# Node units spread two per three ticks under the first gathers, and their output rows early in VectorE's tick

### Which function is being tuned?

```python
h = relu(layernorm(x))
agg = segment_sum(relu(h[src]), dst, N)
x = x + relu(relu((h + agg) @ W1 + b1) @ W2 + b2)      # first layer
h = relu(layernorm(x))
deg = segment_sum(ones, dst, N); dinv = where(deg > 0, deg ** -0.5, 0)
norm = dinv[src] * dinv[dst] * edge_weight
Q, K, V = relu(h @ Wq + bq), h @ Wk + bk, h @ Wv + bv   # as 8 heads of 8
hidden = V * hopwise[0]
for hop in range(3):
    # hop 0: messages norm * outer(relu(K[src] + edge_attr), V[src]);
    # later hops: norm * M[src]
    M = segment_sum(messages, dst, N)
    H = einsum(Q, M); H = H / max(1, norm of H per head)
    hidden = hidden + hopwise[hop + 1] * H
out = x + hidden
```

### What was edited?

Four things. (1) `DENSE_TICKS` starts 32 units at two ticks of every three from 2 to 48, and the other 17 at 51, 53, 55, 57 and then every third tick to 97, save one longer or shorter step; before, 24 started by tick 48 and 25 after. (2) VectorE's output rows (L1171) and x1 (L1176) of a unit move from the end of its tick to the start, ahead of the normalised rows. The second statistics get columns of their own (`HT:E1`), since a tick can now hold both; the ring of x rows has 5 buffers for 4, loads are issued 3 ticks ahead for 4, and the second transposes of the early units have a PSUM bank of their own. (3) The write of the table's two extra columns, one DMA at tick 12, is cut into 28 of 7 slots, one per tick from 12 on. (4) In hop 0 ScalarE writes the values ahead of the queries, and VectorE's outer products stand ahead of its checks of the gathered rows; the slot indices are computed one tick later.

```diff
-RX = 4
+RX = 5
+R1 = 4
+E1, E2 = 2 * HT, 2 * HT + EH
+COLS = 2 * HT + 2 * EH
-DENSE_TICKS = [2 * k for k in range(1, DU + 1)]
+DENSE_TICKS = [t for t in range(2, B0 + 1) if t % 3 != 1]
+for t in range(B0 + 2, C0):
+    if t - DENSE_TICKS[-1] >= (2 if t < B0 + 10 else 3) and (t - 5 <= B0 or t - 5 not in DENSE_TICKS):
+        DENSE_TICKS.append(t)
+DENSE_TICKS = DENSE_TICKS[0:DU]
+TAIL = 7
+TAIL_AT = {12 + i: i * TAIL for i in range(T // TAIL)}
...
+        def turn2_bank(m):
+            return bank[7] if DENSE_TICKS[m] <= B0 else ptd
+        LATE = len([t for t in DENSE_TICKS if t <= B0])
... sync
-                m = DENSE_AT.get(g + 4)
+                m = DENSE_AT.get(g + 3)
-                if g == 12:
+                if g in TAIL_AT:
+                    c = slice(TAIL_AT[g], TAIL_AT[g] + TAIL)
                     sync.wait_ge(tail_set, 2)
-                    sync.dma_start(by_slot(d_tab)[:, :, D:TW], tail[:, :, :]).then_inc(tail_kept, 16)
+                    sync.dma_start(by_slot(d_tab)[:, c, D:TW], tail[:, c, :]).then_inc(tail_kept, 16)
... scalar: hop 0
                     own.add(ins)
+                    own.sync()
+                    act.activation(kvz[u % 3][:, :, D:2 * D], parts[:, :, 1, :], ACT.Copy).then_inc(v_done, 1)
                     act.wait_ge(q_mm, u + 1)
...
-                    own.sync()
-                    act.activation(kvz[u % 3][:, :, D:2 * D], parts[:, :, 1, :], ACT.Copy).then_inc(v_done, 1)
... tensor: the second transposes
                     ten.wait_ge(h1_d, m + 1)
-                    turn_dense(2, h1d[m % 2], turned2_d)
+                    if m == 0:
+                        ten.wait_ge(prep_v, 3)
+                    if m >= LATE:
+                        wait(ten, copied1_d, len([t for t in DENSE_TICKS if t + 1 < g]))
+                    wait(ten, copied2_d, m)
+                    turn_dense(turn2_bank(m), h1d[m % 2], turned2_d)
... vector: now ahead of the normalised rows of a tick, and gone from its end
+                m = DENSE_AT.get(g - 8)
+                if m is not None:
+                    vec.wait_ge(mm3_d, m + 1)
+                    wait(vec, out_kept[m % 2], landed(m - 2, m % 2, 2))
+                    vec.tensor_tensor(flat(rd[m % 2][:, :, :]), pvd[:, :], flat(x1d[m % R1][:, 0, :, :]), ALU.add).then_inc(res_d, 1)
+                m = DENSE_AT.get(g - 4)
+                if m is not None:
+                    vec.wait_ge(mm2_d, m + 1)
+                    wait(vec, res_d, m - R1 + 1)
+                    vec.scalar_tensor_tensor(flat(x1d[m % R1][:, 0, :, :]), pbd[:, :], 0.0, flat(xn[m % RX][:, 0, :, :]),
+                                             ALU.max, ALU.add).then_inc(x1_d, 1)
                 m = DENSE_AT.get(g - 1)
...
```

More of the change, by code:

```diff
@@ L47 @@
 RT = 5
-RX = 4
+RX = 5
+R1 = 4
 NR = 12
-COLS = HT + 2 * EH
+E1, E2 = 2 * HT, 2 * HT + EH
+COLS = 2 * HT + 2 * EH
 B0 = AU
@@ L61 @@
 END = max(F_STEP)
-DENSE_TICKS = [2 * k for k in range(1, DU + 1)]
-assert len(DENSE_TICKS) == DU and all(t % 2 == 0 for t in DENSE_TICKS)
+DENSE_TICKS = [t for t in range(2, B0 + 1) if t % 3 != 1]
[3 more added lines that the diff above has]
+DENSE_TICKS = DENSE_TICKS[0:DU]
+assert len(DENSE_TICKS) == DU
+TAIL = 7
+TAIL_AT = {12 + i: i * TAIL for i in range(T // TAIL)}
 DENSE_AT = {t: m for m, t in enumerate(DENSE_TICKS)}
@@ L69, in stats_at @@
     dense, edge, edge2 = g in DENSE_AT or g - 5 in DENSE_AT, 0 <= g - 1 < 2 * AU, AU <= g - 9 < 2 * AU
-    lo = 0 if dense else HT if edge else HT + EH
-    hi = HT + 2 * EH if edge2 else HT + EH if edge else HT
+    lo = 0 if dense else E1 if edge else E2
+    hi = COLS if edge2 else E2 if edge else E1
     return (lo, hi) if dense or edge or edge2 else None
@@ L199, in gnn @@
         s_dense = ExitStack()
-        xn, x1d = ring("x_nodes", [P, 2, HT, D], RX, s_dense), ring("x1_nodes", [P, 2, HT, D], RX, s_dense)
+        xn, x1d = ring("x_nodes", [P, 2, HT, D], RX, s_dense), ring("x1_nodes", [P, 2, HT, D], R1, s_dense)
         zd, h1d, rd = (ring(n, [P, HT, D], 2, s_dense) for n in ("z_nodes", "h1_nodes", "out_rows"))
         hT1d, a1d, hT2d = (sb(n, [P, DW], F32, s_dense) for n in ("h0_turned", "mlp1", "h1_turned"))
-        sb("spare", [P, 1536], F32, s_dense)
+        sb("spare", [P, 256], F32, s_dense)
         s_a = ExitStack()
@@ L500, in _ @@
             pool.wait_ge(pos_set, 1)
-            pool.wait_ge(tail_kept, 16)
+            pool.wait_ge(tail_kept, 16 * len(TAIL_AT))
             for b in range(3):
@@ L591, in _ @@
                     wait(act, mm3_d, m)
-                    act.activation(hT2d[:, :], ptd[:, :], ACT.Relu).then_inc(copied2_d, 1)
+                    act.activation(hT2d[:, :], turn2_bank(m)[:, :], ACT.Relu).then_inc(copied2_d, 1)
                 m = DENSE_AT.get(g - 3)
@@ L606, in _ @@
                     wait(act, t_kept[u % 3], landed(u - 3, u % 3, 3))
-                    normalise(qp, HT + EH, EH, lambda k: trow[u % 3][:, k, :],
+                    normalise(qp, E2, EH, lambda k: trow[u % 3][:, k, :],
                               lambda k: x1e[u % 4][:, 0, k, :]).then_inc(rows_e, 1)
@@ L612, in _ @@
                     if e < AU:
-                        ins = normalise(qp, HT, EH, lambda k: ag[:, e * EH + k, :], lambda k: xb[:, 0, k, :])
+                        ins = normalise(qp, E1, EH, lambda k: ag[:, e * EH + k, :], lambda k: xb[:, 0, k, :])
                     else:
                         wait(act, turned_e, e - AU - 3)
-                        ins = normalise(qp, HT, EH, lambda k: h0e[e % 4][:, k, :], lambda k: xb[:, 0, k, :])
+                        ins = normalise(qp, E1, EH, lambda k: h0e[e % 4][:, k, :], lambda k: xb[:, 0, k, :])
                     ins.then_inc(normed_e, 1)
@@ L630, in _ @@
                     act.wait_ge(x1_d, m + 1)
-                    act.activation(x1d[m % RX][:, 1, :, :], x1d[m % RX][:, 0, :, :], ACT.Square).then_inc(squared2_d, 1)
+                    act.activation(x1d[m % R1][:, 1, :, :], x1d[m % R1][:, 0, :, :], ACT.Square).then_inc(squared2_d, 1)
                 if g == B0 + 3:
@@ L750, in _, with turn_dense @@
         def _(ten):
-            turned = {1: 0, 2: 0}
             def bias(which, n):
                 return b3[:, which * P:(which + 1) * P].unsqueeze(1).to_broadcast([3, n, P])
-            def turn_dense(which, what, done):
-                wait(ten, copied1_d, turned[1])
-                wait(ten, copied2_d, turned[2])
+            def turn_dense(p, what, done):
                 for k in range(HT // 2):
-                    ins = ten.transpose(ptd[:, k * P:(k + 1) * P], what[:, 2 * k:2 * k + 2, :], ident[:, :])
+                    ins = ten.transpose(p[:, k * P:(k + 1) * P], what[:, 2 * k:2 * k + 2, :], ident[:, :])
                 ins.then_inc(done, 1)
-                turned[which] += 1
             def rows_out(p, lhs, w, which, n, done):
@@ L781, in _ @@
                     wait(ten, x1_e, u)
+                    if u == 0:
+                        ten.wait_ge(copied2_d, LATE)
                     rows_out(pbe, a1e, W2, 0, EH // 2, mm2_e)
@@ L865, in _ @@
                     ten.wait_ge(normed_d, m + 1)
-                    turn_dense(1, zd[m % 2], turned1_d)
+                    wait(ten, copied1_d, m)
+                    late = len([t for t in DENSE_TICKS if t + 6 < g])
+                    if late > LATE:
+                        wait(ten, copied2_d, late)
+                    turn_dense(ptd, zd[m % 2], turned1_d)
                 if g == 6:
@@ L1138, in _ @@
                     wait(vec, turned2_d, m - 1)
-                    own.add(vec.tensor_tensor(h1d[m % 2][:, :, :], x1d[m % RX][:, 0, :, :], each_row(qp[:, 4, 0:HT]), ALU.mult))
+                    own.add(vec.tensor_tensor(h1d[m % 2][:, :, :], x1d[m % R1][:, 0, :, :], each_row(qp[:, 4, HT:E1]), ALU.mult))
                     own.sync()
-                    vec.tensor_tensor(h1d[m % 2][:, :, :], h1d[m % 2][:, :, :], each_row(qp[:, 5, 0:HT]), ALU.add).then_inc(h1_d, 1)
+                    vec.tensor_tensor(h1d[m % 2][:, :, :], h1d[m % 2][:, :, :], each_row(qp[:, 5, HT:E1]), ALU.add).then_inc(h1_d, 1)
                 if g in STAT_NO:
@@ L1146, in _ @@
                         vec.wait_ge(squared2_e, u + 1)
-                        own.add(vec.tensor_reduce(q[:, 0:2, HT + EH:COLS], x1e[u % 4][:, :, :, :], AX.X, ALU.add))
+                        own.add(vec.tensor_reduce(q[:, 0:2, E2:COLS], x1e[u % 4][:, :, :, :], AX.X, ALU.add))
                     if m2 is not None:
                         vec.wait_ge(squared2_d, m2 + 1)
-                        own.add(vec.tensor_reduce(q[:, 0:2, 0:HT], x1d[m2 % RX][:, :, :, :], AX.X, ALU.add))
+                        own.add(vec.tensor_reduce(q[:, 0:2, HT:E1], x1d[m2 % R1][:, :, :, :], AX.X, ALU.add))
                     if m is not None:
@@ L1155, in _ @@
                         vec.wait_ge(squared_e, e + 1)
-                        own.add(vec.tensor_reduce(q[:, 0:2, HT:HT + EH], xe[e % RE][:, :, :, :], AX.X, ALU.add))
```

(17 more changed lines are left out.)

### Where does the old version spend its time?

The page is one execution under the profiler, slowest core; times in us unless marked ns, Lnnn a source line. Parts: engine busy times, 40 slices in busy tenths (PEclk is TensorE's granted clock), DMA queues, the critical chain, the costliest instruction groups (busy, mean ns, idle before and its releaser), DMA issues. The chain is left out here.

```text
span 1812.7 us, 22165 instructions
## 1 busy us (share of the span) xinstructions
PE 1345.3 (74%) x5794; PEld 840.3 (46%) x5794; DVE 1488.8 (82%) x3207; ACT 1015.2 (56%) x2815; POOL 1193.0 (66%) x1185
## 2 busy tenths in 40 slices
PE   3666778788888985777777277778577898877772
PEld 3455666665666664454544033333233344455551
DVE  5866777789989886799999799999456788699992
ACT  4556878768878875455554255555355556333330
POOL 7775666616665531777773577777477777777776
PEclk9787898879978877798998589888799999988886
DMA  4394333334655554699998588888435554466650
GB/s 126 77 51 123 102 104 102 91 94 132 149 134 141 133 135 92 213 323 319 320 318 293 177 288 305 307 309 299 152 98 159 146 160 135 128 174 175 173 152 17
DMA packets 280787, 313.83 MB, mean 173 GB/s; under 512 B 168577, under 2 KB 198137, under 8 KB 268118
## 3 DMA queue, kind: packets, MB, share of 16 engines
q1 hardware_dynamic: 223734, 246.39, 45.3%
q0 software_dynamic: 56928, 66.04, 14.6%
HBM read 214.54 MB, written 161.32 MB: 207 GB/s over the span
## 5 line engine op out<-in xcount | busy, mean ns | idle before, releaser
L924 PE MATMUL bank<-product,ident 128*128 128x512 f32 (+1 forms) x800 | 383.3, 637 | 134.9 <-DVE product L1278 134.9
L533 POOL DMA_INDIRECT state<-state_hop,slot_of_src x392 | 395.6, 1009 | 126.1 <-issue 108.5
L703 ACT ACTIVATE bank<-state,norm 128x512 f32<-128x512 f32 x392 | 251.1, 679 | 254.9 <-DMA state<-state_hop,slot_of_src 221.6
L1278 DVE TENSOR_TENSOR product<-bank,queries 128x512 f32<-128x512 f32 x392 | 261.2, 687 | 90.0 <-ACT bank L703 88.3
L924 PEld LDWEIGHTS bank<-product,ident 128*128 128x128 f32 x800 | 160.9, 206 | 356.0 <-issue 182.7
L495 POOL DMA_INDIRECT x_edges<-in_x,dst_tiles x196 | 199.5, 1018 | 156.9 <-DVE x_edges L1188 97.0
L509 POOL DMA_INDIRECT row_of_src<-node_rows,pos_int x196 | 195.2, 996 | 122.2 <-DMA node_rows<-row_new 62.8
L495 POOL DMA_INDIRECT x_edges<-in_x,src_tiles x196 | 203.1, 1036 | 95.8 <-issue 54.4
L549 POOL DMA_INDIRECT out<-rows,dst_out x196 | 193.1, 985 | 59.7 <-issue 50.0
L831 PE MATMUL bank<-dst_steps,from_here 128*128 128x197 f32 x392 | 98.6, 406 | 101.7 <-ACT row_no L645 75.2
L1276 DVE SCALAR_TENSOR_TENSOR acc<-acc,same_as_before,bank 128x512 f32<-128x512 f32 x196 | 145.2, 741 | 15.9 <-ACT bank L703 15.1
(11 more groups left out here) (220 smaller groups left out, 3033.0 us busy)
## 6 DMA issues: line engine op xcount, KB each, us to landing
state_hop<-acc SPq DMA_DIRECT2D x98, 1024.0 KB, 4.7
x_nodes<-in_x SPq DMA_DIRECT2D x49, 256.0 KB, 3.6
src_row<-in_src_row SPq DMA_DIRECT2D x49, 256.0 KB, 3.6
out<-out_rows SPq DMA_DIRECT2D x49, 256.0 KB
dst_row<-in_dst_row SPq DMA_DIRECT2D x49, 256.0 KB, 4.5
kv_rows<-kv SPq DMA_DIRECT2D x49, 256.0 KB, 3.5
gg<-head_sums SPq DMA_DIRECT2D x98, 128.0 KB
kv_back<-kv_rows SPq DMA_DIRECT2D x49, 256.0 KB
```

The source lines that it names most:

```text
L533: pool.indirect_dma_start(out=mg[u % 4][:, k, :], out_offset=None, in_=d_m[hop - 1], in_offset=bass.IndirectOffsetOnAxis(ap=sidx[:, t:t + ...
L703: act.activation(pw[t % len(pw)][:, :], mg[u % 4][:, k, :], ACT.Copy, scale=wn12[:, t:t + 1]).then_inc(weighted, 1)
L924: ins = ten.matmul(ph[:, 0:k * D].rearrange("p (c j) -> p c j", j=HD), ident[:, :], part, start=(r == 0), stop=(r == HD - 1))
L1278: vec.tensor_tensor(ihj(pr[m % 2][:, u % 2 * EH + k, :]), ihj(pw[t % len(pw)][:, :]), over_j(Q[:, t, :]), ALU.mult).then_inc(multiplied, 1)
```

### How long did it take before?

| | before |
|---|---|
| median of 3 | 1816.89 us (1813.88 to 1824.14) |
| profiled execution | 1815.59 us, span 1812.7 us |
| PE busy | 1345.3 us (74%) |
| DVE busy | 1488.8 us (82%) |
| ACT busy | 1015.2 us (56%) |
| POOL busy | 1193.0 us (66%) |
| granted TensorE clock | 0.86 of full speed |

### What was expected?

The prediction took VectorE to set the pace in both gather stages. Gains of 45 us in the second gathers, 8 us in the first and 1 us in hop 0 made 54 us, so 1763 us, range 1738 to 1795 us.

### Did it help?

New time over old: 0.9525, so faster.

The changed kernel took 1733.99 us (median of 4 runs, 1731.28 to 1737.73) against 1820.52 us (1813.88 to 1828.31) for the kernel before, run beside it. The ratio is 0.9525, with a 95% interval of 0.9479 to 0.9571: faster by 4.75%, some 86 us.

The account below looks back on a forecast made before the run.

Parts of the forecast that it names:

- The loop of waits: First gathers: x1 early in VectorE's tick ends ScalarE's 65 us wait for x1 and VectorE's 55 us wait for the root.
- the 27 us that it left for start-up and leftover waits: First gathers: the part of the forecast 343 us beyond VectorE's 316 us of work.
- The second gathers, 45 us of gain: Second gathers: 52 us of VectorE's work leaves, 339 to 287 us; some returns as waits, so 45 us of gain.
- Eight more units in the first gathers, 52 us: First gathers: VectorE's work rises 52 us to 316 us, yet the stage falls from 351 to about 343 us.
- The placement, by itself: Both gathers: eight units move from the second stage to the first, shifting 52 us of VectorE's work.
- The split write: First gathers: the single write ahead of the 17.9 us wait for an output buffer is spread out; no separate gain given.
- VectorE waiting for TensorE at the start of its tick, the case against: First gathers: VectorE waits 55 us for x1's matmul, stage about 400 us, kernel near 1826 us; slower at 0.08.
- Hop 0, 1 us: Hop 0: the reordering leaves VectorE's work as it is and gains 1 us.

### Why was the prediction right in direction and too small?

The main cause of the gain is the place of two operations, x1 and the output rows of a node unit (1,024 node rows on their way through both layers), at the start of VectorE's tick, its round of the common loop. It is not the new placement of the node units over the two stages in which the edges' source rows (first gathers) and destination rows (second gathers) are fetched. With the two operations early and the units back at the old ticks, every second one, the kernel ran at 0.9506 of the time before (0.9466 to 0.9546), the same as the whole change at 0.9525 (0.9479 to 0.9571); with the new placement and the rows late it ran at 0.9866 (0.9831 to 0.9902).

- **The loop of waits: right.** The prediction read from ScalarE's 65 us wait for x1, and VectorE's 55 us wait for the square root that ScalarE takes after it, that x1 early in the tick would open a loop. VectorE's wait fell to 8.8 us. The prediction also took 60 us of the first gathers' time to be freed by the order and the split write together; without the extra units the first gathers fell from 331.9 to 272.1 us, 59.8 us. That the size fits so closely is partly luck: the waits that it named add up to more (55 and 17.9 us), and the 27 us that it left for start-up and leftover waits were a judgement.
- **The second gathers, 45 us of gain: this is the step that failed.** They fell by 60.6 us, 313.0 to 252.4. The prediction counted only the eight units that leave, 52 us of VectorE's work less 7 for waits, and that term was about right: the placement was worth 43.7 us there. It put the early order at nothing in this stage, without a reason, though the loop of waits stood there as well: VectorE waited 30.6 us for the square root in the kernel before. With the units at the old ticks and the rest of the change in place, that wait was 2.5 us and the stage took 296.1 us, so 16.9 us of the 60.6 came from the rest of the change, 11.7 of them from the order.
- **Eight more units in the first gathers, 52 us: mis-sized.** They cost 41.6 us (272.1 to 313.7), as VectorE's work there rose by 41.7 us (249.8 to 291.4) and not by 52: 32 units start in this stage instead of 24, but the last ones end behind it, and 28 output rows fall in it instead of 21. So the stage gained 18.2 us and not 8. Together with the last point this is the 26 us that the forecast lacked in the two stages: 53 us expected, 78.8 measured (18.2 and 60.6).
- **The placement, by itself: worth nothing.** The prediction's own terms, 45 us out of one stage and 52 us into the other, give it no gain, but the forecast did not draw that conclusion. Measured, it is 41.6 us in against 43.7 us out. VectorE is 91 to 95% busy in both stages once the rows are early, and work moved between two stages with the same limit moves its time along. VectorE's idle time under the first gathers, which gave the room for the units, was opened by the order of the rows, and at the old ticks it had already been turned into time. With the rows late the same placement lost 13 us over the two stages.
- **The split write: right, with no size of its own.** The prediction named the 17.9 us wait for an output buffer behind the single write. With the single write put back alone, the first gathers took 33.7 us more, and VectorE stood 40.0 us for an output buffer. The same wait was 29.6 us in the kernel before with x1 early alone. That a stall costs more where less other idle time is left to hide it would fit these numbers; it was not tested apart.
- **VectorE waiting for TensorE at the start of its tick, the case against: real, but only with half of the change.** With x1 moved early alone, VectorE waited 36.1 us for x1's matmul in the second gathers and that stage showed no gain (319.4 against 313.0 us). With the output rows early as well, the stage took 296.1 us at the same ticks with 7.3 us of that wait, and the changed kernel shows 1.8 us of it. With x1 early and the output rows late, at the new ticks, TensorE waited 55.2 us for the output rows and the kernel ran at 0.9730. The end that the prediction gave this case, 1826 us, takes the full 55 us onto the first stage, which makes that stage 406 us; with its own 400 us it ends at 1820 us.
- **Hop 0, 1 us: too small to test.** Its accumulations ran 265.8 us before and 266.0 us after.

Some ends stay open. Why VectorE waits for x1's matmul in the second gathers when x1 alone is early was seen as a wait only; the chain there was not taken apart. The kernel with the old ticks and both rows late kept 16.5 us of gain in the first gathers, and in it the split write was not separated from the fifth buffer of x rows, the later loads and the extra PSUM bank. That the single write costs 33.7 us beside the rest was measured with these in place. TensorE's granted clock rose with the change, and its share of the gain was not measured.

### What carries over to other kernels?

Where engines run a common loop in program order, put first in an engine's tick what another engine needs in that tick, and ahead of all what frees a bank or buffer: here two operations of 0.69 us per unit, moved to the start, gave 55 us at the old ticks and 70 us at the new. Move work to a stage with idle time only after asking what makes the idle time, and whether the same engine would then be the limit on both sides; if it would, the sum stays. Measure order and placement apart, because either can make the other look good or bad.

### What did the runs show of the hardware?

- **One write of many tiny pieces held up the queue behind it.** 25,088 elements of 8 bytes in one DMA: the next issue on the same queue took 28.9 us in the kernel before, 37.9 us in that kernel with x1 early, and 40.8 us in the changed kernel with that write alone put back. Cut into 28 writes of 896 elements, one per tick, the longest wait for an output buffer was 2.0 us, against 17.9 to 40.0 us. The kernel before (start, us, line):

```profile
100.64 0.64 SPq L410 DMA_DIRECT2D node_rows<-row_tails  x1
106.84 28.88 SPq L345 DMA_DIRECT2D src_row<-in_src_row  x1
```

- **The granted clock fell behind a wait, and the matmuls after it took longer.** In the kernel with the output rows alone late, eight matmuls of the search took 1.60 us at 190 us and 2.99 us at 201 us, after TensorE had waited 3.81 us at 195 us. Windows there (us, busy us of PE, weight loads, DVE, ACT and POOL, granted clock, DMA share, GB/s):

```profile
192.00:194.00 2.00, 0.00 (x0) 0.00 (x0) 1.98 (x3) 2.00 (x9) 1.39 (x2) 1.00 0.95 254
196.00:198.00 2.00, 2.00 (x9) 2.00 (x10) 1.93 (x4) 0.00 (x0) 1.49 (x2) 0.50 0.61 112
202.00:204.00 2.00, 2.00 (x8) 2.00 (x7) 0.00 (x0) 1.05 (x4) 0.68 (x1) 0.50 0.44 65
200.00:206.00 6.00, 6.00 (x22) 4.27 (x20) 1.90 (x6) 4.06 (x14) 2.08 (x3) 0.55 0.48 104
206.00:212.00 6.00, 6.00 (x44) 4.93 (x44) 5.11 (x9) 5.54 (x20) 3.12 (x4) 1.00 0.24 54
```

  A granted clock of 0.50 is the level of 1.2 GHz, and 1.00 is 2.4 GHz. The clock was still 1.00 while TensorE stood idle, was at 0.50 when it worked again, though it was then busy throughout, and was back at 1.00 from 206 us on. The Trainium skill (TensorE: Matmul & The Clock Gate, What's actually happening) says that a clock gate sets the rate by how busy TensorE has lately been; the trace agrees, with the lower level behind the wait and the upper one after work without a wait. Over the whole stages the clock rose with the change from 0.84 to 0.94 under the first gathers and from 0.86 to 0.97 under the second.
